# Attention and score products in one alternating group, and the attention outputs taken by one ScalarE copy

## What was changed

The attention products of the strip before and the score products of the next strip are issued in one loop: one score product (two instructions), then two attention products (four instructions), 16 times. The score takes one quarter ("corner") of the array and the two attention products another. All waits of both groups now stand ahead of the loop. The outputs of attention are written to their banks with the window's row ahead of the window (runs of 7 columns, 28 apart), and ScalarE takes both banks with one copy in the next step; `o_copied` counts one per strip.

```diff
--- before.py
+++ after.py
@@ -548,12 +548,12 @@
                 nc.scalar.copy(xn_hi[st.n % 2][:, :].rearrange("p (w q) -> p w q", q=N), windows_of(xn[st.n % 3]))\
                     .then_inc(hi_done, 1)
 
-            def take_outputs(st, a):
+            def take_outputs(st):
 
                 at_least(act, o_done, st.n + 1)
                 at_least(act, y_done, st.n)
-                src = o_banks[:, a, 0:PAIRS * N].rearrange("p (w i j) -> p w i j", i=WS, j=WS)
-                dst = o_t[:, :].rearrange("p (i w a j) -> p w a i j", w=PAIRS, a=2, j=WS)[:, :, a]
+                src = o_banks[:, :, 0:PAIRS * N].rearrange("p a (r j) -> p a r j", j=WS)
+                dst = o_t[:, :].rearrange("p (r a j) -> p a r j", a=2, j=WS)
                 nc.scalar.activation(dst, src, ACT.Identity, bias=b_qkv[st.stream][:, 2:3]).then_inc(o_copied, 1)
 
             mean_copy(act, "A", 0)
@@ -566,7 +566,7 @@
                 if after is not None:
                     high_part(after)
                 if before is not None:
-                    take_outputs(before, 0)
+                    take_outputs(before)
                 if nxt is not None:
                     if nxt.stream == "B" and nxt.strip == 0:
                         act.wait_ge(weights_ready["B"], 1)
@@ -583,8 +583,6 @@
                 at_phase(cur, (MEAN, VAR), stat_copy(act), order="BA")
                 if nxt is not None:
                     copy_values(nxt)
-                if prev is not None:
-                    take_outputs(prev, 1)
             walk(step)
 
 
@@ -768,18 +766,51 @@
                 at_least(pe, lo_done, st.n + 1)
                 return nc.tensor.matmul(bank[:, 0:TOK], w_high[:, cols], xn_lo[st.n % 2][:, :], start=False, stop=True)
 
-            def scores():
-
-                wins = {place(win): win for win in range(WINS)}
-                for j in range(PAIRS):
-                    for half, hp in ((0, 0), (1, 1), (0, 1), (1, 0)):
-                        win = wins[j, half]
-                        channels = slice(2 * hp * HD, (2 * hp + 2) * HD)
-                        last = nc.tensor.matmul(
-                            score_banks[half * WPAD:half * WPAD + N, hp, j * 2 * N:(j + 1) * 2 * N],
-                            q_t[channels, win * N:(win + 1) * N],
-                            k_pair[channels, win].rearrange("p h k -> p (h k)"), start=True, stop=True)
-                last.then_inc(scores_done, 1)
+            CORNERS = ((0, 0), (1, 1), (0, 1), (1, 0))
+
+            def score(pair, corner):
+
+                half, hp = CORNERS[corner % 4]
+                win = {place(w): w for w in range(WINS)}[pair, half]
+                channels = slice(2 * hp * HD, (2 * hp + 2) * HD)
+                return nc.tensor.matmul(
+                    score_banks[half * WPAD:half * WPAD + N, hp, pair * 2 * N:(pair + 1) * 2 * N],
+                    q_t[channels, win * N:(win + 1) * N],
+                    k_pair[channels, win].rearrange("p h k -> p (h k)"), start=True, stop=True)
+
+            def attend(st, block, corner):
+
+                half, a = CORNERS[corner % 4]
+                keys = slice(a * WPAD, a * WPAD + N)
+                for h in (2 * half, 2 * half + 1):
+                    channels = slice(h * HD, (h + 1) * HD)
+                    last = nc.tensor.matmul(
+                        o_banks[channels, a, 0:PAIRS * N]
+                        .rearrange("p (i w j) -> p w i j", w=PAIRS, j=WS)[:, block], v_sb[st.n % 3][keys, block, channels],
+                        probs_t[keys, h // 2, h % 2, block // 2, block % 2, :], start=True, stop=True)
+                return last
+
+            def attend_and_score(prev, nxt):
+
+                if prev is not None:
+                    at_least(pe, v_copied, prev.n + 1)
+                    at_least(pe, pt_copied, 2 * prev.n + 2)
+                    at_least(pe, o_copied, prev.n)
+                if nxt is not None:
+                    at_least(pe, shifted, 2 * nxt.n)
+                    at_least(pe, q_copied, nxt.n + 1)
+                    at_least(pe, k_copied, 2 * nxt.n + 2)
+                for pair in range(PAIRS):
+                    for corner in range(4):
+                        last = pair == PAIRS - 1 and corner == 3
+                        if nxt is not None:
+                            scored = score(pair, corner)
+                            if last:
+                                scored.then_inc(scores_done, 1)
+                        if prev is not None:
+                            attended = attend(prev, pair, corner + 2)
+                            if last:
+                                attended.then_inc(o_done, 1)
 
             def transpose_probs(st, half):
 
@@ -806,29 +837,13 @@
                                             w[:, 2 * CH:3 * CH], start=True, stop=True)
                 last.then_inc(v_done, 1)
 
-            def attend(st):
-
-
-                at_least(pe, v_copied, st.n + 1)
-                at_least(pe, pt_copied, 2 * st.n + 2)
-                at_least(pe, o_copied, 2 * st.n)
-                for block in range(PAIRS):
-                    for a in range(2):
-                        keys = slice(a * WPAD, a * WPAD + N)
-                        for h in range(HEADS):
-                            channels = slice(h * HD, (h + 1) * HD)
-                            last = nc.tensor.matmul(
-                                o_banks[channels, a, block * N:(block + 1) * N], v_sb[st.n % 3][keys, block, channels],
-                                probs_t[keys, h // 2, h % 2, block // 2, block % 2, :], start=True, stop=True)
-                last.then_inc(o_done, 1)
-
             def project_outputs(st, nxt):
 
                 if nxt is not None:
                     at_least(pe, q_copied, nxt.n + 1)
                 else:
                     at_least(pe, y_taken, st.n)
-                at_least(pe, o_copied, 2 * st.n + 2)
+                at_least(pe, o_copied, st.n + 1)
                 nc.tensor.matmul(y_bank[:, 0:TOK], w_proj[st.stream][:, :], o_t[:, :], start=True, stop=True)\
                     .then_inc(y_done, 1)
 
@@ -855,14 +870,7 @@
                 if nxt is not None:
                     values(nxt, prev)
                 group_averages(pe, cur, prev)
-                if prev is not None:
-                    attend(prev)
-                if nxt is not None:
-                    at_least(pe, shifted, 2 * nxt.n)
-                    at_least(pe, q_copied, nxt.n + 1)
-                    at_least(pe, k_copied, 2 * nxt.n + 2)
-                if nxt is not None:
-                    scores()
+                attend_and_score(prev, nxt)
             walk(step)
```

## What the kernel has to compute

```python
for shift, table in ((3, mask), (0, relative_bias)):
    xw = window_partition(roll(group_norm(x, 32), -shift))   # windows of 49 tokens
    q, k, v = split(xw @ qkv_w + qkv_b)                      # 4 heads of 32 channels
    attn = softmax(q @ k.T * scale + table)                  # 49 x 49 for each window and head
    o = (attn @ v) @ proj_w + proj_b
    x = x + roll(window_reverse(o), shift)
```

## The kernel as it stood

| what | value |
|---|---|
| time of the profiled execution | 711.8 us |
| its span on the slowest core | 710.0 us (cores 705.0 to 710.0) |
| PE / PEld busy | 688.8 us (97%) / 601.9 us (85%) |
| DVE, ACT, POOL busy | 650.1 (92%), 644.4 (91%), 572.9 us (81%) |
| chain that ended last | PE 77%, DVE 12%, issue 3%, POOL 3% |
| attention matmuls, L820 | 8192, 103.5 us busy, mean 211 ns of one |
| score matmuls, L778 | 4096, 115.3 us busy, mean 250 ns of one |
| output copies, L557 (ScalarE) | 256, 128x196 each, 476 and 478 ns at the median |
| granted TensorE clock, 100 to 700 us | 1.00 of full speed |

### Its profile

How to read it: one execution, slowest core, us unless ns; L and a number is a source line. 1 busy time by engine, 2 the same in 40 slices (tenths; PEclk the granted TensorE clock), 3 DMA queues, 4 the chain that set the end, 5 groups by cost and what they waited for, 6 DMA issues and landing times.

```text
span 710.0 us, 37903 instructions; the slowest of 8 cores (705.0 to 710.0 us)
## 1 busy us (share of the span) xinstructions
PE 688.8 (97%) x15440; PEld 601.9 (85%) x15440; DVE 650.1 (92%) x1352; ACT 644.4 (91%) x1442; POOL 572.9 (81%) x642
## 2 busy tenths in 40 slices
PE   5799999999999999999999999999999999999996
PEld 4688888888888888888888888888888888888884
DVE  4699999999999999999999999999999999999995
ACT  1599999999999999999999999999999999999994
POOL 2588898888987979888888888888898888889771
PEclk9899999999999999999999999999999999999998
DMA  8310220111111111111011011000000000011111
GB/s 227 108 33 3 51 61 15 39 50 38 44 50 38 38 51 43 38 51 49 28 55 50 27 50 54 27 15 26 27 15 26 27 14 27 26 37 37 43 43 47
DMA packets 22319, 30.67 MB, mean 43 GB/s; under 512 B 4823, under 2 KB 21000, under 8 KB 22152
## 3 DMA queue, kind: packets, MB, share of 16 engines
q1 hardware_dynamic: 21032, 27.85, 12.9%
q10 hardware_dynamic: 1120, 0.40, 0.3%
HBM read 15.36 MB, written 12.85 MB: 40 GB/s over the span
## 4 chain that ended last, share of the span: by engine, by line
PE 77%; DVE 12%; issue 3%; POOL 3%; DMA 2%; ACT 2%; ACTq 1%; SPq 0%
PE low_banks L804 13%; PE low_banks L778 12%; PE low_banks L790 12%; PE o_banks L820 11%; PE q_bank L832 10%; PE q_bank L766 5%; POOL probs L473 3%; PE q_bank L769 3%; DVE sums L702 3%; PE q_bank L767 3%; PE k_bank L767 2%; PE k_bank L766 2%; PE k_bank L769 2%; DVE neg_max L663 2%; DVE logits L671 2%
## 5 line engine op out<-in xcount | busy, mean ns | idle before, releaser
L473 POOL TENSOR_TENSOR probs<-probs,inv_sums 128x392 f32<-128x392 f32 x256 | 212.7, 852 | 104.7 <-DVE inv_sums L710 104.7
L702 DVE TENSOR_REDUCE sums<-probs 128x8 f32<-128x392 f32 x256 | 136.5, 533 | 18.3 <-ACT probs L515 13.9
L671 DVE TENSOR_TENSOR logits<-low_banks,neg_max 128x392 f32<-128x392 f32 x256 | 132.9, 561 | 4.4
L790 PE MATMUL low_banks<-ident,probs 113*113 113x113 f32 x1024 | 129.8, 266 | 4.0 <-POOL probs L473 2.6
L790 PEld LDWEIGHTS low_banks<-ident,probs 113*113 113x113 f32 x1024 | 123.4, 179 | 10.2 <-POOL probs L473 5.9
L515 ACT ACTIVATE probs<-logits 128x392 f32<-128x392 f32 x256 | 124.5, 546 | 3.2 <-DVE logits L671 2.6
L463 POOL TENSOR_TENSOR xn_lo<-xn,xn_hi 128x392 fp32r<-128x392 f32 x128 | 121.1, 946 | 5.7 <-ACT xn_hi L548 5.7
L663 DVE TENSOR_REDUCE neg_max<-low_banks 128x16 f32<-128x784 f32 x128 | 123.2, 962 | 1.5
L523 ACT COPY probs_t<-low_banks 128x392 f32<-128x392 f32 x256 | 112.3, 485 | 5.4 <-PE low_banks L790 4.9
L778 PE MATMUL low_banks<-k_pair,q_t 64*49 64x98 f32 x4096 | 115.3, 250 | 0.7 <-ACT k_pair L528 0.5
L346 POOL TENSOR_SCALAR xn<-x1r,cur_mean_B,cur_rstd_B 128x392 f32<-128x392 f32 x64 | 109.3, 1708 | 1.3 <-issue 1.3
(11 more groups left out here) (95 smaller groups left out, 1213.7 us busy)
## 6 DMA issues: line engine op xcount, KB each, us to landing
out<-y_t SPq DMA_DIRECT2D x64, 196.0 KB, 3.6
xr<-in_x SPq DMA_DIRECT2D x56, 206.5 KB, 3.5
xr<-in_x SPq DMA_DIRECT2D x8, 295.0 KB, 3.8
bias_tab<-in_bias_rev SPq DMA_DIRECT2D x49, 0.8 KB
mask_tab<-in_mask SPq DMA_DIRECT2D x1, 392.0 KB, 8.4
w_qkv_B<-in_qkv_w_B SPq DMA_DIRECT2D x1, 192.0 KB, 6.9
w_qkv_A<-in_qkv_w_A ACTq DMA_DIRECT2D x1, 192.0 KB, 6.1
group_avg<-in_group ACTq DMA_DIRECT2D x1, 64.0 KB, 3.9
```

The lines of the kernel that those rows point to most:

```text
L473: nc.gpsimd.tensor_tensor(heads, heads, inv, ALU.mult).then_inc(probs_done, 1)
L671: nc.vector.tensor_tensor(logits[:, half], pair_scores(half).rearrange("p (j h k) -> p j h k", h=2, k=N), top, ALU.add).then_inc(shifted, 1)
L702: nc.vector.tensor_reduce(sums[:, 2 * half:2 * half + 2, :].rearrange("p h j -> p (h j)"), heads_of(st, half).rearrange("p h j k -> p (h j ...
L790: last = nc.tensor.transpose(pt_banks[0:PAIR_ROWS, half, b * 128:b * 128 + PAIR_ROWS], probs[st.n % 2][0:PAIR_ROWS, 2 * half + h, 2 * pp:2 ...
```

## Measured

Slower: a run takes 187.8% more time than it did.

The changed kernel takes 2051.55 us (median of 4 runs, 2050.93 to 2053.63), the kernel before 712.87 us in the same comparison. The ratio is 2.878, 95% interval 2.873 to 2.883. All eight cores agree: spans of 2042.3 to 2049.4 us at a mean TensorE clock of 0.682 to 0.685, where the kernel before had 0.983 to 0.994 in its profiled execution.

The account below looks back on a forecast made before the run. The prediction took a chain of steps of about 5.2 us, mostly TensorE, as the bound, with VectorE and ScalarE near full. Saving 0.15 us in each of 128 steps, 19 us, gave 694 us, range 680 to 714.

Parts of the forecast that it names:

- TensorE near full in the steady part, and what happens to it sets the end: Steady steps of about 5.2 us: TensorE busy 99.6 of 100 us, and the chain of waits mostly TensorE.
- 1.15 to 1.25 us for the woven group: Attention and score matmuls of one step, woven together, were to take this on TensorE instead of 1.56 us.
- The room itself (0.3 to 0.4 us): TensorE time saved per step by weaving, as both kinds seemed four deep while eight attention tiles fit.
- The strongest way to slower: TensorE drains at each tile-shape change: 31 changes for one add 3.6 us a step, near 1170 us.
- all ways to slower together: Every outcome in which the changed kernel is slower than before; chance 0.26.
- three waits: Waits between attention and scores, the other possible cause of the 0.13 us gap there, instead of tile shape.
- The early waits only take the slack: Attention also waits for the second key copy (406.68) and second subtraction (406.81), just before its start at 406.89.
- One output copy saves ScalarE 0.15 to 0.3 us a step: ScalarE's output: one copy of 392 columns replaces two of 196 at 0.48 us each.
- the 0.15 us a step that was to reach the end: Net saving counted for each of 128 steps, 19 us in all; VectorE could give back only some 0.25 us.

## Afterwards

### Why the prediction was wrong

**Main cause.** TensorE does not overlap a 64x32 tile (attention) with a 64x64 tile (scores, 49 of its columns used). Each change from one to the other costs a gap in which no matmul starts, at full clock 0.13 us from attention to score and 0.17 us back, and no weight load runs ahead over it. The changed kernel makes 31 such changes in each of 128 steps, where there was one. With the alternation kept exactly, but attention's tile widened to 64x64, the kernel took 751.2 us instead of 2051.6; with the two kinds kept apart and all else of the change left in, 726.3 us. With 7 changes a step instead of 31 it took 801.0 us, 0.12 us for each change added; at 31 changes each costs more, 6.5 us of a step at full clock over 30 of them, since less overlaps in the short packs between. The Trainium skill, "TensorEngine Tiling (Array Packing)", section Key Properties, says that changing the tiling mode drains TensorE, while a mere change of tile does not. These runs agree, and show that 64x32 and 64x64 count as two modes: the gap was there between them (0.13 us with no wait in between) and gone with one shape.

**Where the 1339 us went.** The spans differ by 2049.4 - 710.0 us, 10.5 us for each of 128 steps. At full clock a group takes 16 x 0.505 = 8.1 us instead of 1.56: 6.5 us. About 4.6 us of that are the gaps (16 pairs of 0.13 and 0.17 us, where there was one pair), and about 1.9 us lost overlap: between changes only two or four matmuls are in flight, the two passes of one product on one tile among them, so that starts which took 1.26 us when packed take 16 x 0.20 = 3.2 us. The other 4 us of a step come with the lower clock: rounds of 0.79 instead of 0.50 us later in the group, and in the two steps read 6.2 to 6.3 us instead of 3.6 us for the work behind it, most of it at a granted clock of 0.50. Over all steps, both kinds of matmul are 62% of the chain that ended last, 9.9 us a step, so that of the 4 us about 1.8 fall inside the group and 2.2 behind it. The loss of clock comes with the many changes of shape: it stayed at 0.987 to 0.993 in the kernel with 7 changes and in the one with 31 alternations at one shape. That the few matmuls in flight lower it is the likely link, but no run parts it from the rest. The Trainium skill, "TensorE: Matmul & The Clock Gate", section What's actually happening, says that the gate has just two levels, 4/8 and 8/8; the stretches here show 1.00 and 0.50, and values between only where a stretch holds a transition (0.77).

**Point by point.**

- *TensorE near full in the steady part, and what happens to it sets the end.* Right: it is 98% of the chain after.
- *1.15 to 1.25 us for the woven group.* This step failed, and with it the direction. The estimate counted columns and free tiles as if any two tiles could run together. The group took 9.7 us in one step of the changed kernel and 11.1 us in the next. Even at one shape it took 1.78 us, 0.09 us less than the same work not woven; this was tried only with the wide attention tile. The room itself (0.3 to 0.4 us) was misread too. It rested on both kinds running four deep, attention with four of eight tiles free. The trace of the kernel before says so for the scores only. Here are windows that open ahead of a group, attention's line alone, then that of the scores (window, its us, busy PE and PEld with their counts, clock, DMA); the count of PE is of the matmuls begun by then:

```profile
406.80:406.94 0.14, 0.05 (x8) 0.05 (x12) 1.00 0.00 0
406.80:406.95 0.15, 0.06 (x8) 0.07 (x14) 1.00 0.00 0
406.80:407.10 0.30, 0.21 (x32) 0.21 (x33) 1.00 0.00 0
407.60:407.65 0.06, 0.03 (x4) 0.03 (x4) 1.00 0.00 0
407.60:407.72 0.12, 0.09 (x4) 0.09 (x8) 1.00 0.00 0
```

  Scores start in bursts of four. Attention starts in bursts of eight, its first 32 matmuls in 0.21 us and the other 32 in some 0.4 us, which fits eight places already in use in the first half: the free tiles that the estimate counted on were hardly there.
- *The strongest way to slower: a drain at each change, 3.6 us a step, near 1170 us.* The mechanism was right, and could be read from the kernel before; all ways to slower together had a chance of only 0.26, since three waits stood in the same gap. The waits had nothing to do with it: without them the gap is the same 0.13 us. There was evidence against them in hand. The gap behind the scores was much the same (0.17 us) at other waits. And between the key projection and the transposes, both on the full array and with waits between too, the weight load ran 0.17 us ahead and no gap showed:

```profile
404.27 0.34 PE L769 MATMUL k_bank<-xn_lo,w_hi_A 128*128 128x392 f32 x1
404.27 0.95 PEld L790 LDWEIGHTS low_banks<-ident,probs 113*113 113x113 f32 x8
404.44 0.96 PE L790 MATMUL low_banks<-ident,probs 113*113 113x113 f32 x8
```

  The size was off by a factor of three (3.6 us forecast for this way, 10.5 us measured): the gaps came to 4.6 us and were the smaller part; the overlap lost (1.9 us) and the clock (4 us) were not priced.
- *The early waits only take the slack.* Mis-sized: they cost 14 us by themselves (with attention and scores kept apart, 726.3 us with the waits ahead of both, 712.3 us with the scores' waits back between them). TensorE stood idle ahead of attention; the profile names VectorE's second subtraction for 10.0 us of it, in 14 steps, and nothing for the rest.
- *One output copy saves ScalarE 0.15 to 0.3 us a step.* Just below the low end (busy 644.4 to 626.0 us, 0.14 us a step; one copy of 0.62 to 0.65 us for two of 0.48), and worth nothing at the end: with attention and scores apart and the waits in their old place the ratio is 1.0001 (0.9992 to 1.0011). So of the 0.15 us a step that was to reach the end, nothing did.

### What to carry to other kernels

Before small matmuls are woven to fill the array, compare their tile shapes, not only their places: put products of one shape side by side, and keep a change of shape to the few places where a long group ends. The price of a change is readable beforehand: take the distance from the last start of one group to the first start of the next, and see whether the weight load of the next group starts ahead of its matmul. It is a lower bound: here the gaps were 4.6 of 10.5 us a step. So price the second round too: short packs overlap less, and the clock may fall with them, as it did here, and then the work that nobody touched gets slower as well. Joining two groups also joins their waits, which cost 14 us here.

### What the runs showed of the hardware that I had not expected

- The granted clock fell to 0.50 while the page called TensorE 99% busy. Busy time is no sign that the array is full: 747 matmuls in 100 us against 2284.
- A stretch of 5.4 us of full-array projections, transposes and values behind the group ran at 0.50 before the clock came back (1224.1 to 1229.5 us).
- A 64-wide attention tile costs more than a 32-wide one for the same 49 streamed columns: 0.99 us instead of 0.73 us for 64 matmuls, one start every 0.016 us instead of 0.010 us.
- Writing the outputs in runs of 7 columns instead of one run of 49 costs nothing that shows: attention took 0.74 us before and 0.73 us so.
- Attention matmuls on 64x32 tiles start in bursts of eight, score matmuls on 64x64 tiles in bursts of four (8 in the first 0.05 us of a group, 4 in the first 0.02 us).
